# One matmul for the second norm's sums, two own transposes, the first norm read from PSUM, the bias sum on GpSimd, and another order of the first loads

## The chip, the cores and the metric

The kernel runs on the 8 cores of one Trainium2 chip. Every core runs the same program on its own arrangement of the same 32 images. The metric is the device time of the slowest core in microseconds. The kernel before takes 577.54 us (median of 3 runs, 577.17 to 578.09).

TensorE does the matmuls and transposes, VectorE (DVE) elementwise work and reductions, ScalarE (ACT) activations and copies out of PSUM, GpSimd (POOL) elementwise work in SBUF. SyncE (SP) issues all DMAs.

## The reference

The input is 32 images of 32 x 32 tokens with 192 channels. Two residual blocks follow each other:

```python
def _gn(v, G=32, eps=1e-05):                 # mean and variance of a group: 1024 tokens x 6 channels
    g = v.reshape(B_, H_, W_, G, C_ // G)
    m = jnp.mean(g, axis=(1, 2, 4), keepdims=True)
    s = jnp.var(g, axis=(1, 2, 4), keepdims=True)
    return ((g - m) / jnp.sqrt(s + eps)).reshape(v.shape)

x = x + _L0_conv_ref(_gn(x), ...)            # 4 experts, the best 2 of each token, exact GELU
x = x + _L1_conv_ref(_gn(x), ...)            # two layers of spiking neurons

# inside _L0_conv_ref
    logits = jnp.einsum('bsc,ec->bse', xt, router_w) + router_b
    ...
    hmid = jax.nn.gelu(jnp.einsum('bsc,ehc->bseh', xt, fc1_w) + fc1_b, approximate=False)
    hw = hmid * combine[..., None]
    out = jnp.einsum('bseh,ech->bsc', hw, fc2_w) + jnp.einsum('bse,ec->bsc', combine, fc2_b)

# inside _L1_conv_ref: the 32 images are the steps of a recurrence
    h = jnp.einsum('tbnd,hd->tbnh', x, W1) + b1
    s1 = lif_multistep(h)                    # v = v + (x - v) / 2; s = v >= 1; v = v * (1 - s)
    y = jnp.einsum('tbnh,dh->tbnd', s1, W2) + b2
    s2 = lif_multistep(y)
```

## The kernel before

Each core computes the first block and the statistics of the second norm for all 32 images and all 1024 tokens. Of the second block it computes only its own 128 tokens of each image. An image is eight tiles of 128 tokens, worked on in four pairs.

The program of each engine is written out by hand: a loop over iterations `i`, each cut into nine slots. In iteration `i` the image `i` is in the expert layer's first matmul (`fc1`, slots 0 to 3), the image `i-1` is transposed and goes through the second (`transposes`, `fc2`, slots 4 to 8), and the image `i-2` ends its second norm. The statistics of the first norm are taken two images ahead (`channel_stats(i + 2, ...)`, slots 1 and 2). The spiking block works on groups of two images. Its pieces are put into slots by `lif_plan`: in every second iteration (called A here) stand the three units of its first matmul (`lif1`), in the others (called B) the first half of its second matmul and the outputs of both images (`second`, B's slots 1 and 6).

What the change touches:

- Second norm. ACT squares `x1` and DVE sums the squares of each half of the tiles (`sums_of_squares`, L673). POOL adds tiles together (`sums_of_tiles`, L965 and L968), and DVE sums its result (`sums_of_values`, L678, slot 0 of the next iteration). TensorE adds over the partitions (`group_norm2`, L385: two matmuls of 64 columns), and DVE picks each channel's group (`pick_groups2`, L684) and sums (`means2`, L692).
- Own tokens. Three transposes (L394 to L396) put them into `misc_ps`: channels 0 to 127, channels 64 to 191, and channels 128 to 191 once more over rows 0 to 63. The doubled rows later hold the high and the low part of a value split in two.
- First norm. DVE copies four numbers out of PSUM (`read_groups1`, L652, slot 6), multiplies (L657) and adds (L661) in slot 7 and bounds (L666) in slot 8. POOL takes the root (L930, L932), and ACT normalizes (L511) two full images' halves, for the next image.
- Second bias. DVE computes `carry2 = 0.5 v2 + half_b2` (L813) ahead of each output, then the potential (L819), the new state (L824) and the result (L827).
- POOL's order in an iteration: the root of the second norm (L938), the eight multiplications `mixed = gelu * weight` (`mix`, L954), `sums_of_tiles`, the root of the first norm. `mix` waits for the expert weights, which DVE writes in slot 5 (L774) right behind the residual of the first pair (L787).
- Start. SP issues the first loads in one list; the third image (`load_cols(3)`) stands behind the weights of the second block. ACT splits those weights into high and low parts at the ends of iterations 0, 1 and 2 (`weights_high`), and POOL takes the low parts (`weights_low`). DVE sets a row of ones in each of the four `xT` buffers.

## Time and profile before

| | |
|---|---|
| median of 3 runs | 577.54 us (577.17 to 578.09) |
| the profiled execution | 579.19 us |
| its spans, core 0 to 7 | 575.0, 574.0, 571.3, 576.7, 572.3, 577.4, 571.1, 573.4 us |
| core shown (slowest) | core 5, span 577.4 us |
| PE busy | 558.7 us, 97% |
| DVE busy | 521.2 us, 90% |
| ACT busy | 367.8 us, 64% |
| POOL busy | 313.6 us, 54% |
| DMA | 56.18 MB, 97 GB/s over the span |

An instruction's busy time begins where the one before it still ends, so an engine with a full queue shows starts that lie closer together than the durations; the step from start to start is what an instruction costs in a queue. TensorE shows one float32 matmul as two records, a float32 transpose as one. Spans of POOL are rough. Iteration A's first `lif1` unit marks a pair of images; thirteen pairs from 76.83 to 508.81 us are alike.

### The profile page before, as it was taken

The page shows a single profiled execution, that of the slowest core. Times are in us where ns is not written, and L with a number is a line of the kernel's source. Part 1 is how long each engine was busy: PE and PEld are TensorE (multiplying, and loading weights), DVE is VectorE, ACT ScalarE, POOL GpSimd, SP SyncE. Part 2 cuts the span into 40 slices and gives each one's busy share as a digit, 9 for nine tenths or more (in the row PEclk, how much of TensorE's full clock was granted, in tenths as well). Part 3 has the DMA queues.
Part 4 walks back from the last instruction along what each step waited for, and adds up shares of the span by engine and source line. Part 5 has one row for each costly group of instructions (what it writes and reads, how often), then busy time and mean ns, then how long its engine had stood idle before and what let it go on. Part 6 is the DMA issues. An engine that isn't in the chain of part 4 may idle for free.

```text
span 577.4 us, 12304 instructions; the slowest of 8 cores (571.1 to 577.4 us)
## 1 busy us (share of the span) xinstructions
PE 558.7 (97%) x3838; PEld 546.5 (95%) x3838; DVE 521.2 (90%) x1703; ACT 367.8 (64%) x927; POOL 313.6 (54%) x492
## 2 busy tenths in 40 slices
PE   6889999999999999999999999999999999999995
PEld 6779999999999999999999999999999999999895
DVE  5648899999999999999999999999999999979776
ACT  2456775777767576776757667775757777675641
POOL 1327746675555567655556766555566655555620
PEclk8779999999999999999999999999999999999998
DMA  8933334423234343313434331333434132121000
GB/s 219 211 86 111 110 110 111 124 64 83 90 110 124 111 124 87 98 51 111 124 110 124 108 105 36 103 118 109 124 110 125 58 80 98 55 69 62 9 8 20
DMA packets 15740, 56.18 MB, mean 97 GB/s; under 512 B 2743, under 2 KB 8252, under 8 KB 12604
## 3 DMA queue, kind: packets, MB, share of 16 engines
q1 hardware_dynamic: 15676, 55.40, 33.9%
q8 instruction: 31, 0.51, 0.4%
q14 instruction: 33, 0.27, 0.2%
HBM read 52.25 MB, written 3.15 MB: 96 GB/s over the span
## 4 chain that ended last, share of the span: by engine, by line
PE 86%; DVE 4%; SPq 3%; DMA 2%; issue 2%; POOL 1%; ACT 1%; POOLq 0%; DVEq 0%
PE f_ps L374 15%; PE f_ps L375 14%; PE f_ps L334 13%; PE f_ps L336 13%; PE lif_ps L420 9%; PE lif_ps L436 7%; PE t_ps L360 4%; PE t_ps L361 4%; SPq L305 2%; DMA xT<-x_cols 2%; PE misc_ps L385 2%; PE f_ps L420 2%; POOL mixed L954 1%; DVE bn L631 1%; PE misc_ps L394 1%
## 5 line engine op out<-in xcount | busy, mean ns | idle before, releaser
L954 POOL TENSOR_TENSOR mixed<-gelu,mixed 128x192 f32<-128x192 f32 x256 | 138.2, 572 | 27.1 <-DVE mixed L774 27.0
L334 PE MATMUL f_ps<-fc_w,xT 96*128 96x196 f32 x512 | 130.5, 336 | 3.9 <-ACT xT L511 2.2
L374 PE MATMUL f_ps<-fc_main,hT_main 128*128 128x192 f32 x512 | 130.0, 335 | 0.6 <-ACT hT_tail L522 0.3
L336 PE MATMUL f_ps<-fc_w,xT 97*128 97x196 f32 x512 | 129.2, 333 | 0.0
L375 PE MATMUL f_ps<-fc_tail,hT_tail 68*128 68x192 f32 x512 | 125.9, 327 | 0.0
L938 POOL TENSOR_TENSOR rstd<-var,minus_half 128x2 f32<-128x2 f32 x32 | 22.4, 701 | 187.4 <-DVE var L705 187.4
L334 PEld LDWEIGHTS f_ps<-fc_w,xT 96*128 96x128 f32 x512 | 90.9, 193 | 5.5 <-ACT gelu L506 2.8
L336 PEld LDWEIGHTS f_ps<-fc_w,xT 97*128 97x128 f32 x512 | 93.1, 193 | 0.0
L375 PEld LDWEIGHTS f_ps<-fc_tail,hT_tail 68*128 68x128 f32 x512 | 91.0, 191 | 0.0
L631 DVE BATCH_NORM_STATS2 bn<-xT 96x6 f32<-96x512 f32 x128 | 79.9, 676 | 11.0 <-DMA xT<-x_cols 11.0
L374 PEld LDWEIGHTS f_ps<-fc_main,hT_main 128*128 128x128 f32 x512 | 84.3, 191 | 4.1 <-issue 3.3
L511 ACT ACTIVATE xT<-xT,shift,rstd 96x1024 f32<-96x1024 f32 x64 | 79.5, 1244 | 9.5 <-POOL shift L932 9.5
L787 DVE TENSOR_TENSOR x<-f_ps,xs 128x384 f32<-128x384 f32 x128 | 70.3, 550 | 16.4 <-PE f_ps L375 16.3
L965 POOL TENSOR_TENSOR halves<-x 128x384 f32<-128x384 f32 x64 | 76.8, 1218 | 4.4 <-DVE x L787 4.4
L530 ACT ACTIVATE squares<-x 128x768 f32<-128x768 f32 x64 | 54.2, 847 | 28.3 <-DVE x L787 28.2
L505 ACT ACTIVATE logits<-f_ps 128x8 f32<-128x8 f32 x128 | 22.3, 174 | 76.9 <-PE f_ps L336 76.9
L506 ACT ACTIVATE gelu<-f_ps 128x384 f32<-128x384 f32 x128 | 62.2, 487 | 0.0
L360 PE MATMUL t_ps<-ident,mixed 128*128 128x128 f32 x256 | 61.5, 273 | 0.0
L361 PE MATMUL t_ps<-ident,mixed 128*68 128x128 f32 x256 | 61.3, 273 | 0.0
L673 DVE TENSOR_REDUCE sums<-squares 128x32 f32<-128x768 f32 x64 | 59.1, 944 | 0.5
L521 ACT ACTIVATE hT_main<-t_ps 128x256 f32<-128x256 f32 x128 | 48.8, 382 | 12.3 <-PE t_ps L361 12.1
L436 PE MATMUL lif_ps<-w_parts,spikes 128*128 128x192 f32 x384 | 51.6, 284 | 3.0 <-DVE spikes L805 3.0
(103 smaller groups left out, 1131.6 us busy)
## 6 DMA issues: line engine op xcount, KB each, us to landing
xT<-x_cols SPq DMA_DIRECT2D x32, 768.0 KB, 7.4
xs<-x_rows SPq DMA_DIRECT2D x32, 768.0 KB, 4.8
out<-result SPq DMA_DIRECT2D x32, 96.0 KB, 4.3
w_raw<-w_t SPq DMA_DIRECT2D x1, 576.0 KB
u<-w_t SPq DMA_DIRECT2D x1, 384.0 KB
u<-w_t SPq DMA_DIRECT2D x2, 192.0 KB
fc_w<-fc_cat SPq DMA_DIRECT2D x2, 73.5 KB
fc_main<-fc_rows SPq DMA_DIRECT2D x1, 96.0 KB
```

The lines of the kernel that those rows point to most:

```text
L334: nc.tensor.matmul(f1_out[p % 2][:, a, :], cols[0:CUT, 0, tile], fc1_w[0:CUT, 0, :], start=True, stop=False)
L336: last = nc.tensor.matmul(f1_out[p % 2][:, a, :], cols[:, 1, tile], fc1_w[:, 1, :], start=False, stop=True)
L360: nc.tensor.transpose(bank[:, P * a:P * a + P], tile[:, 0:P], ident[:])
L361: last = nc.tensor.transpose(bank[0:TAIL + E, 2 * P + P * a:2 * P + P * a + P], tile[:, P:CE], ident[:])
L374: nc.tensor.matmul(f2_out[p % 2][:, a, :], hT_main[:, tile], fc2_main[:], start=True, stop=False)
L375: last = nc.tensor.matmul(f2_out[p % 2][:, a, :], hT_tail[:, tile], fc2_tail[:], start=False, stop=True)
L436: last = nc.tensor.matmul(lif_ps[:, 0:C], spikes[:, m, n, :], w2_parts[:, m, part, :], start=m == 0 and part == 0, stop=m == M - 1 and par ...
L511: last = nc.scalar.activation(place, place, ACT.Identity, bias=shift1[:, g:g + 1], scale=rstd1[:, g:g + 1])
L631: last = nc.vector.bn_stats(bn1[:, g, h, :], cols[0:CUT, g, half])
L787: nc.vector.tensor_tensor(x1[:, tiles, :], f2_out[p % 2], xs[t % ROW_RING][:, tiles, :], ALU.add)\
L954: last = nc.gpsimd.tensor_tensor(mixed[i % 2][:, j, 0:C].rearrange("p (e u) -> p e u", e=E), gelu[i % 2][:, j, :].rearrange("p (e u) -> p ...
L965: nc.gpsimd.tensor_tensor(halves[:, 2 * h:2 * h + 2, :], x1[:, PAIRS * h:PAIRS * h + 2, :], x1[:, PAIRS * h + 2:PAIRS * h + 4, :], ALU.add)
```

## The change

The second norm's sums are one matmul of 128 columns, and the two halves are added behind it: `picked2` has twice the elements, and `means2` sums over two axes. The third own transpose is gone; the low part is written to the rows 0 to 63. The first norm's square and variance read PSUM, all in slot 6. POOL computes `carry2 = v2 + b2` without the factor, and DVE's potential takes the factor in. POOL sets the rows of ones. SP's list is ordered otherwise: image 0 in two halves, then the first weights, images 1 and 2, `fc2`, rows 0, image 3, rows 1, and last the second block's weights. Image 0 is normalized in two halves of its tokens. Image 1 is normalized one slot earlier. Six more warm-up matmuls stand behind `fc1(0, 3)`. ACT's work on the second block's weights is at the ends of iterations 1 and 2.

```diff
-            load_cols(0)
+            sp.dma_start(xT[0][0:CUT, 0, :], x_cols[0][:, 0, :]).then_inc(first_cols, 16)
+            sp.dma_start(xT[0][0:CUT, 1, :], x_cols[0][:, 1, :]).then_inc(cols_loaded[0], 16)
             for dst, src in (
...
-                (ident[:], identity), (gmask[:], group_mask),
             ):
                 sp.dma_start(dst, src).then_inc(first_in, 16)
             load_cols(1)
             load_cols(2)
+            for dst, src in (
+                (ident[:], identity), (gmask[:], group_mask),
+                (fc2_main[:], fc2_rows[0:P]), (fc2_tail[0:TAIL], fc2_rows[P:C]), (fc2_tail[TAIL:TAIL + E], fc2_b),
+            ):
+                sp.dma_start(dst, src).then_inc(fc2_in, 16)
             load_rows(0)
+            load_cols(3)
+            load_rows(1)
...
-                for h in range(2):
-                    last = nc.tensor.matmul(misc_ps[:, 0:2 * GROUPS], ones[:],
-                                            sums2[:, h, :, :].rearrange("p k g -> p (k g)"), start=h == 0, stop=h == 1)
-                last.then_inc(gn2_done, 1)
+                nc.tensor.matmul(misc_ps[:, 0:4 * GROUPS], ones[:], sums2[:].rearrange("p h k g -> p (h k g)"),
+                                 start=True, stop=True).then_inc(gn2_done, 1)
...
-                nc.tensor.transpose(misc_ps[:, P:2 * P], x1[:, 0, C - P:C], ident[:])
-                nc.tensor.transpose(misc_ps[0:TAIL, P:2 * P], x1[:, 0, P:C], ident[:]).then_inc(x1T_written, 1)
+                nc.tensor.transpose(misc_ps[:, P:2 * P], x1[:, 0, C - P:C], ident[:]).then_inc(x1T_written, 1)
...
+                    if (i, slot) == (0, 3):
+                        warm_up(WARM_UP // 2, lif_ps)
...
+            def normalize_first():
+                act.wait_ge(rstd1_ready, 1)
+                for h in range(2):
+                    for g in range(2):
+                        place = xT[0][0:CUT, g, S // 2 * h:S // 2 * h + S // 2]
+                        last = nc.scalar.activation(place, place, ACT.Identity, bias=shift1[:, g:g + 1],
+                                                    scale=rstd1[:, g:g + 1])
+                    last.then_inc(first_xhat if h == 0 else xhat_ready, 1)
...
-                    if slot == 8 and 0 <= i < 3:
-                        weights_high(i)
+                    if (i, slot) == (1, 8):
+                        weights_high(0)
+                    if (i, slot) == (2, 8):
+                        weights_high(1)
+                        weights_high(2)
...
-                nc.vector.tensor_copy(gstat1[:], gn1_out.rearrange("p (g k) -> p g k", g=2))\
-                    .then_inc(gn1_read, 1)
+                means = gn1_out.rearrange("p (g k) -> p g k", g=2)[:, :, 0]
+                land("gmean1", nc.vector.tensor_copy(gmean1[:], means))
...
+                land("square1", nc.vector.tensor_tensor(square1[:], means, gmean1[:], ALU.mult))
...
+                nc.vector.scalar_tensor_tensor(var1[:], gn1_out.rearrange("p (g k) -> p g k", g=2)[:, :, 1], -GN_EPS,
+                                               square1[:], ALU.add, ALU.add).then_inc(gn1_read, 1)
...
+                nc.vector.tensor_tensor(picked2[:].rearrange("p m h k g -> p m (h k) g"),
+                                        sums.to_broadcast([P, 2, 4, GROUPS]),
+                                        gmask[:].unsqueeze(2).to_broadcast([P, 2, 4, GROUPS]), ALU.mult)\
...
-                land("stat2", nc.vector.tensor_reduce(stat2[:], picked2[:], AX.X, ALU.add))
+                land("stat2", nc.vector.tensor_reduce(stat2[:], picked2[:].rearrange("p m h k g -> p m k h g"),
+                                                       AX.XY, ALU.add))
...
-                land("carry2", nc.vector.scalar_tensor_tensor(carry2[:], v2[:], 0.5, half_b2[:], ALU.mult, ALU.add))
...
-                nc.vector.tensor_tensor(u2[:], lif_ps[:, 0:C], carry2[:], ALU.add).then_inc(y_read, 1)
+                nc.vector.scalar_tensor_tensor(u2[:], carry2[:], 0.5, lif_ps[:, 0:C], ALU.mult, ALU.add)\
+                    .then_inc(y_read, 1)
...
+                nc.gpsimd.tensor_tensor(carry2[:], v2[:], b2_rows[:], ALU.add).then_inc(carry2_ready, 1)
...
             for i in range(-2, ITERATIONS):
+                if i == 4:
+                    second_carry(0)
+                second_carries(i, range(0, 4))
                 if 0 <= i - 2 < T:
                     inverse_root2(i - 2)
                 if 0 <= i < T:
                     mix(i)
+                second_carries(i, range(4, SLOTS))
                 if 0 <= i - 1 < T:
                     sums_of_tiles(i - 1)
                 if i + 2 < T:
                     inverse_root1(i + 2)
-                if i in (1, 2):
-                    weights_low(i - 1)
+                if i in (2, 3):
+                    weights_low(i - 2)
```

`second_carries(i, slots)` issues, for each output of the plan in these slots of iteration `i`, the carry of the image after it; each waits for `v2_ready` of the image.

POOL, an iteration B, before (`mixed` is the product with the expert weights, `halves` the sums of tiles):

```order
L938 TENSOR_TENSOR rstd<-var,minus_half 128x2 [waits normed,var2_ready]
L940 TENSOR_TENSOR shift<-stat,rstd 128x2
L954 TENSOR_TENSOR mixed<-gelu,mixed 128x192 [waits mix_ready]
L954 TENSOR_TENSOR mixed<-gelu,mixed 128x192 x7
L965 TENSOR_TENSOR halves<-x 128x384 [waits x1_ready,sums_ready]
L965 TENSOR_TENSOR halves<-x 128x384 [waits x1_ready]
L968 TENSOR_TENSOR halves<-halves 128x384
```

The same place in the changed kernel, with the lines of the changed file:

```order
L960 TENSOR_TENSOR rstd<-var,minus_half 128x2 [waits normed,var2_ready]
L962 TENSOR_TENSOR shift<-stat,rstd 128x2
L976 TENSOR_TENSOR mixed<-gelu,mixed 128x192 [waits mix_ready]
L976 TENSOR_TENSOR mixed<-gelu,mixed 128x192 x7
L999 TENSOR_TENSOR carry<-v,b_rows 128x192 [waits v2_ready]
L987 TENSOR_TENSOR halves<-x 128x384 [waits x1_ready,sums_ready]
L987 TENSOR_TENSOR halves<-x 128x384 [waits x1_ready]
L990 TENSOR_TENSOR halves<-halves 128x384
```

In B the carry of slot 6's image stands between `mixed` and `halves`. The carry of slot 1's image stands ahead of `rstd`, and in A there is none.

ACT at the end of iteration 2 before, where `w_parts` is the high part of the second block's second weights, and `logits` and `gelu` read the first matmul's result:

```order
L530 ACTIVATE squares<-x 128x768 [waits sums_ready,x1_ready]
L496 ACTIVATE w_parts<-w_raw 128x6x192 [waits halved]
L505 ACTIVATE logits<-f_ps 128x8 [waits mixed_ready,mix_ready,fc1_done]
L506 ACTIVATE gelu<-f_ps 128x384
L505 ACTIVATE logits<-f_ps 128x8 [waits fc1_done]
```

And now:

```order
L552 ACTIVATE squares<-x 128x768 [waits sums_ready,x1_ready]
L506 ACTIVATE w_raw<-w_raw 128x1152
L509 ACTIVATE w_parts<-w_raw 128x6x192 [waits halved]
L518 ACTIVATE logits<-f_ps 128x8 [waits mixed_ready,mix_ready,fc1_done]
L519 ACTIVATE gelu<-f_ps 128x384
```

The halving of `w_raw` stood at the end of iteration 0, and now stands here, ahead of iteration 3's first GELU.

## Rows read from the trace of the kernel before

**Rows 1.** The page, chain that ended last: shares of the span by engine.

```profile
PE 86%; DVE 4%; SPq 3%; DMA 2%; issue 2%; POOL 1%; ACT 1%; POOLq 0%; DVEq 0%
```

**Rows 2.** Pairs of images: stretch, length, busy of PE, PEld, DVE, ACT, POOL, clock, DMA.

```profile
242.91:276.08 33.17, 33.17 (x234) 32.58 (x233) 32.06 (x107) 22.52 (x57) 19.42 (x31) 1.00 0.35 104
276.08:309.48 33.40, 33.30 (x234) 32.67 (x233) 32.38 (x107) 22.51 (x57) 19.44 (x31) 1.00 0.34 100
...
sum 431.98, PE 431.72 PEld 424.15 DVE 417.27 ACT 292.75 POOL 251.57; mean PE 33.21 PEld 32.63 DVE 32.10 ACT 22.52 POOL 19.35
```

**Rows 3.** Timeline of PE: start, duration, line, tiles, records.

```profile
248.79 0.56 PE L385 MATMUL misc_ps<-sums,ones 128*128 128x64 f32 x4
249.16 0.36 PE L420 MATMUL lif_ps<-x1n,w_hi 128*128 128x256 f32 x1
...
255.41 0.27 PE L394 MATMUL misc_ps<-ident,x 128*128 128x128 f32 x1
255.52 0.27 PE L395 MATMUL misc_ps<-ident,x 128*128 128x128 f32 x1
```

**Rows 4.** Chain of waits in the pair from 442.23: start, us, what.

```profile
452.27 1.56 POOL mixed L954 x3
...
460.94 0.03 DVE sums L678
...
469.77 0.56 PE f_ps L374 x2
```

**Rows 5.** Timeline of POOL, one iteration A and one B.

```profile
252.93 4.68 POOL L954 TENSOR_TENSOR mixed<-gelu,mixed 128x192 f32<-128x192 f32 x8 [0.65 <-DVE mixed L774]
...
270.27 4.14 POOL L954 TENSOR_TENSOR mixed<-gelu,mixed 128x192 f32<-128x192 f32 x8
274.37 2.40 POOL L965 TENSOR_TENSOR halves<-x 128x384 f32<-128x384 f32 x2
```

**Rows 6.** Timeline of DVE around these.

```profile
248.99 0.56 DVE L796 SCALAR_TENSOR_TENSOR u<-v,u 128x384 f32<-128x384 f32 x1
249.65 0.18 DVE L739 TENSOR_SCALAR denom_e<-tanh 128x32 f32<-128x32 f32 x1
...
262.71 0.34 DVE L813 SCALAR_TENSOR_TENSOR carry<-v,half_b 128x192 f32<-128x192 f32 x1
...
277.95 0.55 DVE L678 TENSOR_REDUCE sums<-halves 128x32 f32<-128x384 f32 x1 [0.20 <-POOL halves L968]
```

**Rows 7.** DVE by line: count, busy us, mean ns, idle us ahead and releaser.

```profile
L787 DVE TENSOR_TENSOR x<-f_ps,xs 128x384 f32<-128x384 f32 x128 | 70.3, 550 | 16.4 <-PE f_ps L375 16.3
L657 DVE TENSOR_TENSOR square<-gstat 96x2 f32<-96x2 f32 x32 | 13.4, 419 | 0.1
L684 DVE TENSOR_TENSOR picked<-misc_ps,gmask 128x128 f32<-128x128 f32 x32 | 9.0, 281 | 0.3 <-PE misc_ps L385 0.3
L692 DVE TENSOR_REDUCE stat<-picked 128x4 f32<-128x128 f32 x32 | 7.3, 230 | 0.1
L652 DVE COPY gstat<-f_ps 96x4 f32<-96x4 f32 x32 | 4.7, 147 | 2.2 <-PE f_ps L348 2.2
```

**Rows 8.** Core 5, start of the program: windows (PE alone), POOL, DVE, PE.

```profile
23.00:33.00 10.00, 9.50 (x29) 0.50 0.92 211
...
25.12 3.75 POOL L954 TENSOR_TENSOR mixed<-gelu,mixed 128x192 f32<-128x192 f32 x8 [6.38 <-DVE mixed L774]
...
34.73 2.47 DVE L631 BATCH_NORM_STATS2 bn<-xT 96x6 f32<-96x512 f32 x4 [7.22 <-DMA xT<-x_cols]
...
43.78 0.27 PE L394 MATMUL misc_ps<-ident,x 128*128 128x128 f32 x1
```

**Rows 9.** Core 2, the same stretch: first transpose and first own transpose.

```profile
30.12 0.27 PE L360 MATMUL t_ps<-ident,mixed 128*128 128x128 f32 x1
...
36.59 0.27 PE L394 MATMUL misc_ps<-ident,x 128*128 128x128 f32 x1
```

**Rows 10.** Timeline of ACT in iteration 2's end, core 5.

```profile
61.42 1.15 ACT L496 ACTIVATE w_parts<-w_raw 128x1152 fp32r<-128x1152 f32 x1
```

More of the change, by code:

```diff
@@ L438, in lif2, with warm_up @@
                 last.then_inc(lif2_done, 1)
[L441 removed]
+            def warm_up(count, bank=t_ps[1]):
                 for _ in range(count):
[L443 removed]
+                    nc.tensor.matmul(bank[:, 0:P], ones[:], ones[:], start=True, stop=True)
             pe.wait_ge(ones_set, 1)
@@ L591, in _ @@
                         out_of_psum(t, slot - 3)
-                    earlier = 2 if i == 0 else 0
-                    if slot in (4 - earlier, 5 - earlier) and 0 <= i + 1 < T:
+                    earlier = 3 if i == 0 else 0
+                    if (i, slot) == (-1, 4):
+                        normalize_first()
+                    if slot in (4 - earlier, 5 - earlier) and 1 <= i + 1 < T:
                         normalize(i + 1, slot + earlier - 4)
@@ L924, in _ @@
             fence()
+            for r in range(COL_RING):
+                last = nc.gpsimd.memset(xT[r][CUT:CUT + 1, 1, :], 1.0)
+            last.then_inc(rows_set, 1)
+            fence()
             def inverse_root1(i):
```

100 lines of the change are left out of this document (51 added, 49 removed).

## The prediction

> **What bounds the kernel now.** The page's chain of waits comes first: 86% of the span is TensorE [rows 1]. Taken alone, that says that each matmul removed comes back in full. The windows over pairs of images show how regular this is: 33.2 us a pair, TensorE busy throughout, VectorE for 32.1 us [rows 2]. VectorE has 1.1 us to spare in 33, so the next question is what ends when TensorE gets faster.
>
> The one pair that is longer, 33.40 instead of 33.17, answers it [rows 2]. The other long pair starts at 442.23, and there the chain leaves TensorE: it goes through GpSimd's `mixed` from 452.27, the sums of `halves` on VectorE at 460.94, and comes back to TensorE at 469.77 in `fc2` [rows 4]. A small delay on that way made the whole pair longer, so that way has next to no slack. I follow it as a loop. VectorE's expert weights release `mixed`, which had waited 0.65 us for them [rows 5]; `mixed` and `halves` run without a gap on GpSimd [rows 5]; VectorE waits 0.20 us for `halves` [rows 6] and then works in one piece up to the next expert weights. The only slack I find in a pair is in iteration A: L796 starts at 248.99 and takes 0.56, so L739 could start at about 249.47, as starts come some 0.08 ahead of the end before them; it starts at 249.65, held by ScalarE's tanh, which stands behind copies that wait for TensorE [rows 6]. That is 0.17 us. The VectorE and GpSimd loop is 33.03 us long by itself, TensorE's 33.2. A gain on TensorE alone is worth 0.17 us a pair, whatever its size.
>
> **The steady pairs, part by part.** *TensorE.* The four records of the second norm take 0.37 us from start to start of what follows [rows 3]. A record with 128 columns steps by 0.11 [rows 3], so two take 0.22: 0.15 less per image. The own transpose is 0.11 less. Together 0.26 per image, 0.52 a pair, and by the paragraph above hidden, unless the loop shortens too.
>
> *The second norm on VectorE.* `picked` and `stat` read twice the elements. From 192 elements in 0.34 [rows 6] to 384 in 0.55 [rows 7] is 1.1 ns an element; 128 more cost 0.14, I take 0.135. Both instructions stand between the tanh and the expert weights, in the loop: 0.27 per image, 0.54 a pair. From below 0, if the broadcast reads are limited by something else than elements (0.28 and 0.23 for 128 [rows 7] speak against it); from above 0.56, another 0.28 each.
>
> *The carry.* VectorE loses 0.34 to 0.38 us at L813 twice a pair [rows 6]. The one in B's slot 1 stands in the loop's VectorE part: 0.38 less. The one in slot 6 stands beside GpSimd's `mixed`, so its time is not on the way. On GpSimd the same carry lies free in slot 1, where GpSimd idles, but in slot 6 it stands between `mixed` and `halves`, and VectorE's sum waits for `halves`. Its cost is that of one instruction of 128x192: `mixed` takes 3.75 us for eight at the start [rows 8], 0.47 each. The bounds are 0.3 (half of a `halves` step of 1.2 [rows 5], less what overlaps) and 0.82, as contended ones get longer: eight take 4.14 and 4.68 [rows 5] beside VectorE.
>
> *First norm from PSUM.* L657 takes 0.42 us on two elements, the copy of four out of PSUM 0.15 [rows 7]. Two such steps get some 0.2 us shorter each, 0.4 per image. Nothing waits for them: VectorE is ahead of `halves` there. So 0 on the path. The read of PSUM is later released to `fc2`'s last pair; that is 0.4 us later in VectorE's queue, with L813's 0.3 gone ahead of it, and I take 0. The Trainium skill (SBUF — State Buffer, Who interferes with whom) says that a VectorE instruction with two SBUF inputs and a GpSimd instruction that reads SBUF block each other for a whole instruction. L657's 0.42 against L652's 0.15 agrees. The same rule speaks against the change elsewhere: the new carry on GpSimd reads two tiles, and blocks, or is blocked by, VectorE's instructions beside it. What that would give is rival 3.
>
> *Sum of a pair.* 33.03 + 0.54 (second norm) - 0.38 (carry in slot 1) + 0.47 (carry in slot 6) - 0.10 (B's `mixed` is 0.39 longer than the undisturbed one, and L813 is one of the VectorE instructions beside it; a quarter of that) = 33.56. The mixed loop, which goes through TensorE between B's `fc2` and A's tanh, was 33.2 and gets 0.54 - 0.38 - 0.11: 33.25. I take 33.5, 0.3 more than before. Bounds: 33.0 with both doubtful costs at their lowest, 33.9 at their highest. Thirteen pairs: +3.9 us (-2.6 to +9).
>
> **The start.** Core 5 is slowest because its fourth image comes late: VectorE waits 7.22 us for it [rows 8]. Its own transpose of image 0 starts at 43.78 [rows 8], core 2's at 36.59 [rows 9]. In the new order this image stands ahead of the second block's weights and biases in SP's list, so the wait goes. What is late next is `mixed` of image 0. It needs the last GELU of image 0, and that hangs on image 1's arrival, at most half a microsecond earlier. So `mixed` still ends at 25.12 + 3.75 = 28.9 [rows 8]. From first transpose to own transpose core 2 needs 6.47 [rows 9]: 35.5 at best. In core 5 the granted clock was 0.50 (1.2 GHz) for the 10 us from 23, 9.5 of them busy [rows 8]; TensorE had idled ahead of it, waiting for image 1 to be normalized. The six warm-up matmuls fill that stretch, but the earlier start of image 0 leaves an idle stretch of about 2 us ahead of image 1. I charge 2 us for a low clock: 37.5, a gain of 6.3 (3 to 8.3).
>
> *Beside it.* TensorE's savings count before the spiking block runs: three own transposes, two second norms, -0.6. ScalarE's halving of `w_raw` costs what its like does, 1.15 [rows 10], now ahead of iteration 3's first GELU; TensorE waited there already, so all of it shows: +1.15. At the other end of iteration 0, where it stood, the wait is covered by `mixed`. The last images run like a pair (+0.2), and VectorE loses two carries ahead of the last spikes, with the longer second norm against it: -0.4.
>
> **Sum.** -6.3 - 0.6 + 1.15 + 3.9 + 0.2 - 0.4 = -2.05. The profiled execution took 579.19 us (span 577.4, so 1.8 lie outside it) and gets to 577.1. The median of the runs is 1.65 lower than the profiled one: 577.54 - 2.05 = 575.5.
>
> **Rivals.**
> 1. *The loop doesn't lengthen.* The carry on GpSimd falls into time gained by less blocking, and the wide instructions cost less than by element. For it: VectorE loses 0.8 us of work in A and B beside GpSimd. Against it: `mixed` and `halves` have no gap. Pairs of 33.1 give -1.3 instead of +3.9: 570.3.
> 2. *TensorE bounds alone*, and each record removed comes back. For it: 86% of the chain [rows 1]. Against it: rows 4 and 5. Pairs of 33.2 - 0.52 give -6.8 instead of +3.9: 564.8.
> 3. *GpSimd becomes the bound, slower than before.* One mechanism: the carry between `mixed` and `halves` in B, longer by blocking, with VectorE's sum behind it. It decides from where a pair gets 0.57 us longer, which takes back 7.4 of the start's gains; at 33.9 a pair it is +9 instead of +3.9: 580.6. For it: 4.14 and 4.68 for eight beside VectorE, 3.75 alone. Against it: VectorE arrives earlier and has time.
> 4. *The start gives little.* The clock falls in the new idle stretch, or the loads contend among eight cores. With 2 us instead of 6.3: 579.8.
>
> **How the numbers follow.** Forecast 0.46, with its own range 573.5 to 577.8; rival 1 0.22; rival 2 0.07; rival 3 0.16; rival 4 0.09. A difference of 0.2% (1.15 us) is what a measurement of this kernel can tell from none, so faster means under 576.4. Of the forecast's 0.46 I give 0.29 to faster, 0.13 to the same, 0.04 to slower; rivals 1 and 2 are faster, 3 slower, 4 mostly slower. That is 0.58, 0.16, 0.26. The range takes in rival 1 and half of rival 3: 569 to 581.5.
>
> **What would show it.** The pair's length in the windows (33.5; 33.1 or 32.7 for rivals 1 and 2). VectorE's idle time ahead of the sum of `halves` in B, about 1 us or more instead of 0.2. TensorE idle in steady state ahead of `fc2`, some 0.8 us a pair. `picked` at 0.41 and `stat` at 0.36 us, GpSimd's carry at 0.5. The first own transpose at 37.5 in all cores, and no wait for the fourth image. A wait of 1.5 us for the GELU in iteration 3. The forecast is wrong if the pair is below 33.2 or the first own transpose stays above 40.

## The result, and the profile after

The changed kernel is slower: 583.66 us (median of 4 runs, 581.17 to 584.7) against 577.36 us for the kernel before on the same chip (4 runs), a ratio of 1.011 with a 95% interval from 1.008 to 1.014. The forecast was 575.5 us in a range of 569.0 to 581.5, so even its upper end was too low. The profiled execution took 583.67 us, the one of before 579.19: by the two traces 4.5 us are to be explained. One of the seven executions of narrow_norm (below) took 599.24 us, in a slower state that some executions of any program on all cores show, and its ratio is worked out without it.

The page of core 4, the slowest: busy time of each engine, then the chain of waits by engine.

```profile
PE 552.1 (95%) x3754; PEld 538.0 (92%) x3754; DVE 505.5 (87%) x1667; ACT 366.2 (63%) x928; POOL 337.6 (58%) x528
...
POOL 33%; issue 23%; PE 17%; DVE 17%; POOLq 8%; ACT 2%; DVEq 0%
```

Before, TensorE held 86% of the chain [rows 1]. Now GpSimd, an engine that is busy for 58% of the span, holds a third of it. The busy shares alone tell nothing of this.

Three marks in the program, the same in both kernels, show where the time is: the first `lif1` matmul, the first `lif1` matmul of the last group of two images (called the last pair here; images 30 and 31 follow as groups of one), and the end. The first of them in the timeline of TensorE, core 4:

```profile
71.42 0.36 PE L430 MATMUL lif_ps<-x1n,w_hi 128*128 128x256 f32 x1 [0.34 <-DVE x1n L745]
```

| | before, core 5 | after, core 4 | difference | forecast |
|---|---|---|---|---|
| start to first `lif1` | 76.83 | 71.42 | -5.4 | -5.75 |
| the pairs between | 464.1 | 471.4 | +7.3 | +4.1 |
| from the last pair's first `lif1` to the end | 36.4 | 39.1 | +2.7 | -0.4 |

The start gave nearly what it should. The pairs took back 7.3 us where 4.1 were forecast, and the end cost 2.7 us where a gain of 0.4 was forecast. Two pairs of core 4 in the windows; the columns are those of [rows 2]:

```profile
239.93:273.71 33.78, 32.87 (x228) 32.10 (x227) 31.18 (x105) 22.42 (x57) 20.74 (x33) 1.00 0.34 101
273.71:307.50 33.79, 32.87 (x228) 32.10 (x228) 31.19 (x105) 22.42 (x57) 20.74 (x33) 1.00 0.34 100
```

A pair is 33.79 us, and now all engines are idle in it: TensorE for 0.9 us, VectorE for 2.6, GpSimd for 13. No engine is full, so a loop across engines sets the length. VectorE's and GpSimd's waits between 110 and 540 us of core 4 (waiting line, releaser, us in total, times, longest):

```profile
DVE sums L709 <- POOL halves L990: 28.0, 24, 1.2
...
POOL carry L999 <- DVE v L850: 26.9, 13, 2.1
```

VectorE waits 1.2 us for GpSimd's `halves` in each image, where it waited 0.2 us in one of two [rows 6]. GpSimd's timeline of core 4 shows what stands in the way, from the end of an iteration B through an iteration A into the next B:

```profile
269.70 2.60 POOL L976 TENSOR_TENSOR mixed<-gelu,mixed 128x192 f32<-128x192 f32 x5
272.26 0.77 POOL L999 TENSOR_TENSOR carry<-v,b_rows 128x192 f32<-128x192 f32 x1
272.99 2.16 POOL L987 TENSOR_TENSOR halves<-x 128x384 f32<-128x384 f32 x2
...
284.55 5.28 POOL L976 TENSOR_TENSOR mixed<-gelu,mixed 128x192 f32<-128x192 f32 x8 [0.65 <-DVE mixed L807]
289.79 2.45 POOL L987 TENSOR_TENSOR halves<-x 128x384 f32<-128x384 f32 x2
292.38 0.99 POOL L990 TENSOR_TENSOR halves<-halves 128x384 f32<-128x384 f32 x1
...
296.54 0.65 POOL L999 TENSOR_TENSOR carry<-v,b_rows 128x192 f32<-128x192 f32 x1 [2.07 <-DVE v L850]
```

Two things are to be seen. The carry of slot 6 (272.26) takes 0.77 us between `mixed` and `halves`, in the way. The carry of slot 1 (296.54) waits 2.07 us for VectorE's `v`, and costs nothing, since GpSimd has nothing else to do there. And in A, where no carry stands in the way, the eight `mixed` take 5.28 us; they took 4.68 [rows 5].

**The loop, cut into four ways.** I read the loop from start to start of two VectorE instructions, the expert weights (L807, L774 before) and the sum of `halves` (L709, L678 before). The way from weights to sum leads over GpSimd, the way from sum to the next weights over VectorE alone. Each number is a mean over the stretch from 230 to 400 us of one core (of before_carry the least and the most among the eight); their sum is the pair. The last column says how long VectorE waits for `fc2` beside A's `mixed`.

| kernel | A, over GpSimd | A to B, VectorE | B, over GpSimd | B to A, VectorE | pair | waits for `fc2` in A |
|---|---|---|---|---|---|---|
| before | 8.78 | 8.56 | 7.94 | 7.94 | 33.2 | 0.55 |
| after | 9.11 | 8.44 | 8.27 | 8.01 | 33.8 | 0 |
| late_carry | 9.11 | 8.44 | 7.71 | 8.21 | 33.5 | 0 to 0.2 |
| carry_vector | 9.11 | 8.83 | 7.88 | 8.09 | 33.9 | 0.1 to 0.2 |
| narrow_norm | 9.11 | 8.17 | 8.29 | 7.75 | 33.3 | 0 to 0.2 |
| first_norm_sbuf | 8.77 | 8.44 | 8.35 | 8.01 | 33.6 | 0 |
| before_carry | 8.88 to 9.09 | 8.17 | 8.35 | 7.70 | 33.1 to 33.3 | 0.2 |
| before_wide | 8.79 | 8.83 | 7.94 | 8.21 | 33.8 | 0 to 0.2 |
| before_psum | 8.78 | 8.56 | 7.83 | 7.93 | 33.1 | 0.55 |
| before_own | 8.78 | 8.57 | 7.89 | 7.94 | 33.2 | 0.55 |
| late_narrow | 8.78 | 8.17 | 7.73 | 7.95 | 32.6 | 0.57 |
| late_narrow_whi | 8.78 | 8.17 | 7.74 | 7.94 | 32.6 | 0.6 |
| late_narrow_sbuf_whi | 8.78 | 8.17 | 7.79 | 7.94 | 32.7 | 0.6 |
| late_sbuf_whi | 8.79 | 8.45 | 7.79 | 8.20 | 33.2 | 0 to 0.2 |

From before to after, 0.61 us: +0.33 in A, -0.12 on the way to B, +0.33 in B, +0.07 on the way back.

### The profile page after: what moved, and what is told of

The parts are those of the page before. It is cut to its first block, busy times and chain, and to the rows that moved or that the text cites. A ratio compares the mean times of both kernels' runs of the same rounds, so it can differ in the third digit from the quotient of the medians.

```text
span 581.9 us, 12140 instructions; the slowest of 8 cores (577.3 to 581.9 us)
## 1 busy us (share of the span) xinstructions
PE 552.1 (95%) x3754; PEld 538.0 (92%) x3754; DVE 505.5 (87%) x1667; ACT 366.2 (63%) x928; POOL 337.6 (58%) x528
## 3 DMA queue, kind: packets, MB, share of 16 engines
q1 hardware_dynamic: 15788, 55.40, 33.3%
## 4 chain that ended last, share of the span: by engine, by line
POOL 33%; issue 23%; PE 17%; DVE 17%; POOLq 8%; ACT 2%; DVEq 0%
POOL mixed L976 19%; POOLq L936 8%; POOL halves L987 7%; DVE bn L661 4%; POOL halves L990 4%; PE f_ps L387 3%; PE f_ps L388 3%; PE f_ps L347 2%; PE f_ps L430 2%; PE f_ps L349 2%; DVE x L820 2%; PE lif_ps L448 1%; POOL carry L999 1%; DVE u L829 1%; PE lif_ps L430 1%
## 5 line engine op out<-in xcount | busy, mean ns | idle before, releaser
L976 POOL TENSOR_TENSOR mixed<-gelu,mixed 128x192 f32<-128x192 f32 x256 | 144.4, 597 | 19.0 <-DVE mixed L807 19.0
L347 PE MATMUL f_ps<-fc_w,xT 96*128 96x196 f32 x512 | 128.9, 332 | 3.4 <-ACT gelu L519 3.4
L349 PE MATMUL f_ps<-fc_w,xT 97*128 97x196 f32 x512 | 127.9, 330 | 0.0
L524 ACT ACTIVATE xT<-xT,shift,rstd 96x1024 f32<-96x1024 f32 x62 | 76.9, 1240 | 0.0
L552 ACT ACTIVATE squares<-x 128x768 f32<-128x768 f32 x64 | 54.0, 844 | 34.6 <-DVE x L820 33.2
L987 POOL TENSOR_TENSOR halves<-x 128x384 f32<-128x384 f32 x64 | 72.3, 1148 | 3.9 <-DVE x L820 3.9
```

Source lines behind the costliest of these rows:

```text
L347: nc.tensor.matmul(f1_out[p % 2][:, a, :], cols[0:CUT, 0, tile], fc1_w[0:CUT, 0, :], start=True, stop=False)
L349: last = nc.tensor.matmul(f1_out[p % 2][:, a, :], cols[:, 1, tile], fc1_w[:, 1, :], start=False, stop=True)
L524: last = nc.scalar.activation(place, place, ACT.Identity, bias=shift1[:, g:g + 1], scale=rstd1[:, g:g + 1])
L976: last = nc.gpsimd.tensor_tensor(mixed[i % 2][:, j, 0:C].rearrange("p (e u) -> p e u", e=E), gelu[i % 2][:, j, :].rearrange("p (e u) -> p ...
L987: nc.gpsimd.tensor_tensor(halves[:, 2 * h:2 * h + 2, :], x1[:, PAIRS * h:PAIRS * h + 2, :], x1[:, PAIRS * h + 2:PAIRS * h + 4, :], ALU.add)
```

## The experiments

Four questions: is the carry in slot 6 the loss, is it the wide second norm, why is A longer, and is TensorE a bound at all. Further runs ask what a kernel without these losses takes. Beside experiments 1 to 4 the kernel before took 578.7 us (16 runs), beside 5, 6, 9 and 10 it took 579.0 (7 runs), beside the other four 579.2 (7 runs).

**1. late_carry**: GpSimd's carry of slot 6 goes behind the first norm's shift.

```diff
-                second_carries(i, range(4, SLOTS))
                 if 0 <= i - 1 < T:
                     sums_of_tiles(i - 1)
                 if i + 2 < T:
                     inverse_root1(i + 2)
+                second_carries(i, range(4, SLOTS))
```

> The changed kernel with one edit: GpSimd's second carry of a pair stands behind halves and the first norm's shift instead of between mixed and halves. Theory 1 (a pair of 33.80 us is the loop of VectorE and GpSimd, and 0.33 of its extra 0.61 us is this carry of 0.73 us, less 0.40 us by which mixed and halves around it got shorter): the pair gets 0.33 us shorter, 33.45 to 33.5, and the whole some 4 us, 579 to 580. Theory 2 (the loop is set by VectorE's wider instructions of the second norm, and GpSimd has time): the pair stays at 33.8, VectorE's wait for halves in B goes from 1.2 to about 0.5 us.

Measured: pair 33.47, 577.26 us (10 runs), a ratio of 0.996 (0.994 to 0.998) to before. Theory 1 holds and theory 2 falls. The carry is gone from the way, in its new place it is shorter than the 0.77 it took ahead of `halves`, and VectorE's wait for `halves` in B is back at 0.2 us. GpSimd in B, core 0:

```profile
266.98 3.98 POOL L976 TENSOR_TENSOR mixed<-gelu,mixed 128x192 f32<-128x192 f32 x8
270.93 2.33 POOL L987 TENSOR_TENSOR halves<-x 128x384 f32<-128x384 f32 x2
273.40 1.00 POOL L990 TENSOR_TENSOR halves<-halves 128x384 f32<-128x384 f32 x1
...
275.34 0.59 POOL L999 TENSOR_TENSOR carry<-v,b_rows 128x192 f32<-128x192 f32 x1
```

B's way is 0.56 us shorter, the pair only 0.36 (33.83 to 33.47): the way back is 0.20 longer, as VectorE now has to wait for the tanh again, as it did before [rows 6]. The total fell more than the pairs give, as the end is 1.7 us shorter too (below).

**2. carry_vector**: both carries back on VectorE, at the old place.

```diff
+                    for piece in seconds:
+                        second_carry(*piece)      # nc.vector.tensor_tensor(carry2, v2, b2_rows, add)
                     for piece in chains:
                         chain_potentials(*piece)
```

> The changed kernel with both carries back on VectorE, where they stood before. Theory 1: B's way over GpSimd gets 0.33 us shorter, and the carry of slot 1 puts 0.38 us back on VectorE between sum of halves and expert weights, so the pair stays at 33.75 to 33.9: the move of the carries as a whole costs nothing, the second norm and mixed in A make the loss. Rival (the carry on GpSimd is the whole loss, as it keeps GpSimd and VectorE from each other): the pair is back at 33.2 to 33.4.

Measured: pair 33.9, one time of 583.8 us. Theory 1 holds: 0.39 us less in B, 0.39 more on the way from A to B. As the change places them, the two carries on GpSimd gain nothing: one gains what the other loses.

**3. narrow_norm**: two matmuls of 64 columns, `picked` and `stat` over 128 elements, as before.

```diff
-                nc.tensor.matmul(misc_ps[:, 0:4 * GROUPS], ones[:], sums2[:]..., start=True, stop=True)
+                for h in range(2):
+                    last = nc.tensor.matmul(misc_ps[:, 0:2 * GROUPS], ones[:], sums2[:, h, :, :]...,
+                                            start=h == 0, stop=h == 1)
```

> The changed kernel with the second norm as it was: two matmuls of 64 columns, picked and stat over 128 elements. Theory 1: each of the four instructions is 0.13 us shorter and stands in the loop between sum of halves and expert weights, so the pair is 0.50 us shorter, 33.3, and the whole 6.5 us, 577. Theory 2 of another kind (GpSimd alone bounds: VectorE arrives earlier, waits longer for halves): the pair stays at 33.8.

Measured: pair 33.3, 575.14 us (7 runs), 0.994 (0.991 to 0.997) of before. The forecast of theory 1 to the tenth: 0.27 less on the way to B, 0.26 less on the way back. VectorE did not wait longer for `halves` instead, since GpSimd starts when VectorE's weights are there: an earlier VectorE moves the whole loop.

**4. first_norm_sbuf**: the first norm's four numbers are copied to SBUF, and square and variance read the copy. Both, and the bound, also go back to the slots that they had before (7 and 8 instead of 6 and 7), so the edit takes back source and place together.

```diff
-                land("gmean1", nc.vector.tensor_copy(gmean1[:], means))
+                nc.vector.tensor_copy(gstat1[:], gn1_out...).then_inc(gn1_read, 1)
...
-                land("square1", nc.vector.tensor_tensor(square1[:], means, gmean1[:], ALU.mult))
+                land("square1", nc.vector.tensor_tensor(square1[:], gstat1[:, :, 0], gstat1[:, :, 0], ALU.mult))
```

> The changed kernel with the first norm's square and variance read from a copy in SBUF, as before. Theory 1 (mixed of A takes 5.27 us instead of 4.68 because VectorE, freed of two slow instructions, puts a v and a part of spikes more beside it): mixed of A falls to 4.7 to 4.9, and the pair to 33.4 to 33.6. Rival (mixed is longer for another reason, TensorE being ahead so that VectorE no longer waits 0.55 us for fc2 beside it): mixed of A stays at 5.2 to 5.3, and the pair at 33.8 or longer.

Measured: pair 33.6, one time of 580.08 us. The pair is what theory 1 said, but its reason is wrong in one half: `mixed` stayed at 5.27 us. What got shorter stands behind it. GpSimd's single instructions in A, first of the changed kernel (core 4), then of this one (core 7, with VectorE's `u` behind them):

```profile
288.74 1.09 POOL L976 TENSOR_TENSOR mixed<-gelu,mixed 128x192 f32<-128x192 f32 x1
289.79 1.00 POOL L987 TENSOR_TENSOR halves<-x 128x384 f32<-128x384 f32 x1
290.75 1.48 POOL L987 TENSOR_TENSOR halves<-x 128x384 f32<-128x384 f32 x1
```

```profile
253.59 1.09 POOL L976 TENSOR_TENSOR mixed<-gelu,mixed 128x192 f32<-128x192 f32 x1
254.64 1.01 POOL L987 TENSOR_TENSOR halves<-x 128x384 f32<-128x384 f32 x1
255.61 1.00 POOL L987 TENSOR_TENSOR halves<-x 128x384 f32<-128x384 f32 x1
256.75 1.14 POOL L990 TENSOR_TENSOR halves<-halves 128x384 f32<-128x384 f32 x1
...
256.45 0.57 DVE L828 SCALAR_TENSOR_TENSOR u<-v,u 128x384 f32<-128x384 f32 x1
```

One `halves` takes 1.00 us or 1.48. The question is which VectorE instruction lies beside the longer one. VectorE of the changed kernel:

```profile
288.71 0.54 DVE L837 SCALAR_TENSOR_TENSOR v<-u 128x384 f32<-128x384 f32 x1
289.18 0.41 DVE L838 TENSOR_SCALAR spikes<-u 128x384 fp32r<-128x384 f32 x1
...
289.97 0.93 DVE L704 TENSOR_REDUCE sums<-squares 128x32 f32<-128x768 f32 x1
290.83 0.54 DVE L829 SCALAR_TENSOR_TENSOR u<-v,u 128x384 f32<-128x384 f32 x1
```

`u` (290.83, 0.54 us) lies in the second `halves`, which is 0.48 longer. `v` and `spikes` lie in the last `mixed`, which takes 1.09 instead of 0.50. The 0.93 us of `sums` lie beside a `halves` of 1.00, so they cost it nothing. In first_norm_sbuf `u` starts at 256.45, when the second `halves` is nearly done: 0.16 us of it lie beside that one, 0.14 in the gap behind it, and the rest beside the last `halves`, which takes 1.14 instead of 0.99. So `u` costs GpSimd 0.15 us there and not 0.48. Counted from the start of `mixed`, `u` comes after 6.28 us in the changed kernel and after 7.04 here. So the first norm as the change has it brings `u` 0.76 us forward, onto the start of GpSimd's second `halves`. The Trainium skill (SBUF — State Buffer, Who interferes with whom) says that an instruction of VectorE with two SBUF inputs and one of GpSimd that reads SBUF exclude each other for the whole instruction, and that a reduction on VectorE never does so. By that rule, the traces agree: 0.48 us for a `u` of 0.54, nothing for a `sums` of 0.93.

**5. before_carry**: the kernel before with GpSimd's carries alone, placed as in the changed kernel.

```diff
+                second_carries(i, range(0, 4))
                 if 0 <= i - 2 < T:
                     inverse_root2(i - 2)
                 if 0 <= i < T:
                     mix(i)
+                second_carries(i, range(4, SLOTS))
```

> The kernel before with one part of the change: both second carries on GpSimd, in slot 6 between mixed and halves. Theory (the move of the carries is a wash: 0.38 us less on VectorE after the sum of halves of A, 0.33 more on GpSimd in B; the loss lies in the wide second norm, and in A, where VectorE's u falls on halves): the pair stays within 0.1 of 33.2 us. Rival (the carry on GpSimd makes the loss): 33.6 to 33.8.

Measured: 33.3 us in core 5, 33.1 in core 6, one time of 581.72 us. The theory holds for the pairs: 464.1 us between the marks in core 5, as before. A's way changes from pair to pair within a core, 8.81 or 9.16 us; experiment 7 comes back to it. The 581.72 come from its end: the slowest core has 39.0 us behind the last pair's first `lif1`, with the clock low. That was in no expectation of mine, and is taken up under the end.

**6. before_wide**: the kernel before with the wide second norm alone (the reverse of experiment 3's diff).

> The kernel before with one part of the change: one matmul of 128 columns for the second norm, picked and stat over 256 elements. Theory: four instructions longer by 0.13 us in the loop of VectorE and GpSimd, less the 0.17 us that VectorE waited for the tanh: the pair goes from 33.2 to 33.5 to 33.7 us. Rival (TensorE is the bound, as the chain of waits says, and gets 0.30 shorter): 32.9 to 33.2.

Measured: pair 33.76, a little above the 33.5 to 33.7 expected, one time of 585.09 us, more than any run of the changed kernel. 0.27 on the way to B and 0.26 on the way back; A and B over GpSimd stay as they were. TensorE has two records less for each image and nothing comes back. This one part costs nearly as much as the pairs lose as a whole, 0.53 of 0.61 us.

**7. before_psum**: the kernel before with the first norm read from PSUM alone (the reverse of experiment 4's diff).

> The kernel before with one part of the change: the first norm's square and variance read PSUM. Theory (two small VectorE instructions get 0.6 us shorter, VectorE comes to its u earlier and this falls on GpSimd's second halves in A, as between first_norm_sbuf with 8.77 us and the changed kernel with 9.11): A's way from expert weights to the sum of halves goes from 8.78 to about 9.1, the pair from 33.2 to 33.3 to 33.5. Rival (fewer SBUF reads of VectorE beside GpSimd, so less blocking): 32.9 to 33.2.

Measured: pair 33.1 to 33.2, A's way 8.78, one time of 578.3 us. My theory fell here: A's way didn't get longer, and the pair lies in the rival's range, as B's way is up to 0.1 us shorter. What differs from the pair after / first_norm_sbuf is a wait of VectorE beside A's `mixed`: here, as before, VectorE waits 0.55 us for `fc2`. `u` still comes 0.3 us earlier than in the kernel before, 7.0 us behind the expert weights instead of 7.3. But now it starts when GpSimd's second `halves` has been running for 0.54 us, and it is `u` that gets longer, while `halves` stays at 1.00 (core 5):

```profile
258.54 1.00 POOL L963 TENSOR_TENSOR halves<-x 128x384 f32<-128x384 f32 x1
...
259.08 0.88 DVE L797 SCALAR_TENSOR_TENSOR u<-v,u 128x384 f32<-128x384 f32 x1
```

The four combinations are all in the table: with the wait of 0.55 us, 8.78 from PSUM and 8.78 from SBUF (late_narrow, late_narrow_sbuf_whi); with 0.2 us or none, 9.11 from PSUM and 8.77 to 8.79 from SBUF (after, first_norm_sbuf, late_sbuf_whi). Of these four only one has the cost. But they aren't the whole rule: before_carry has the first norm from SBUF, and its A's way is 9.2 us in 17 of 40 iterations (230 to 400 us, all eight cores) and 8.8 in the others. What goes with the cost in all fourteen kernels is the place of `u`: 9.1 to 9.2 us wherever it starts 6.5 us behind the expert weights, 8.8 wherever it starts 7.0 to 7.4 us behind them.

**8. before_own**: the kernel before with two own transposes alone.

```diff
-                nc.tensor.transpose(misc_ps[:, P:2 * P], x1[:, 0, C - P:C], ident[:])
-                nc.tensor.transpose(misc_ps[0:TAIL, P:2 * P], x1[:, 0, P:C], ident[:]).then_inc(x1T_written, 1)
+                nc.tensor.transpose(misc_ps[:, P:2 * P], x1[:, 0, C - P:C], ident[:]).then_inc(x1T_written, 1)
```

> The kernel before with one part of the change: two own transposes instead of three, 0.22 us a pair less on TensorE. Theory (the pair of 33.2 us is already set by the loop of VectorE and GpSimd, and TensorE, busy by its records, has 0.6 us to spare, as it does the same in 32.6 in late_narrow): the pair stays within 0.1 of 33.2. Rival (TensorE is the bound): 33.0.

Measured: pair 33.19, one time of 579.15 us. TensorE's gain is worth 0.04 us a pair (463.1 to 463.6 us between the marks in the eight cores, 463.8 to 464.1 before, over 14 pairs). TensorE wasn't the bound.

**9. late_narrow**: the edits of experiments 1 and 3 together.

> The changed kernel with two edits: GpSimd's carry of slot 6 behind halves and the first norm's shift, and the second norm as before. Theory: by the measured stretches of the loop (9.11 in A, 8.17, 7.71 in B, 7.71) it is 32.7 us, less than TensorE needs (33.2 less 0.22 for the own transposes), so the pair is 33.0 to 33.1 and TensorE bounds again; the whole 3 us less than narrow_norm on the same chip, 572. Rival (the two edits overlap, as each puts the wait elsewhere): 33.3, as narrow_norm alone.

Measured: pair 32.6, 566.29 us (4 runs), 0.978 (0.975 to 0.981) of before. That is better than either theory. One edit gave 0.36 us a pair, the other 0.52, both give 1.20. What lies beyond their sum is A's way at 8.78 again (0.33). With the loop short enough TensorE is no longer ahead, VectorE waits for `fc2` again, and `v` and `spikes` miss the last `mixed`. Core 5: two pairs in the windows, then VectorE's wait and GpSimd's `mixed` in A.

```profile
234.10:266.67 32.57, 32.57 (x233) 32.40 (x231) 31.20 (x105) 22.34 (x57) 20.41 (x33) 1.00 0.37 104
266.67:299.29 32.62, 32.62 (x233) 32.43 (x231) 31.24 (x105) 22.32 (x57) 20.42 (x33) 1.00 0.36 104
...
245.16 0.56 DVE L820 TENSOR_TENSOR x<-f_ps,xs 128x384 f32<-128x384 f32 x1 [0.57 <-PE f_ps L388]
...
244.20 4.68 POOL L976 TENSOR_TENSOR mixed<-gelu,mixed 128x192 f32<-128x192 f32 x8 [0.65 <-DVE mixed L807]
```

TensorE is busy all the time in a pair of 32.6 us, as it was in a pair of 33.2 [rows 2], with the same matmuls but two transposes of 0.11 us. So "busy throughout" before held 0.4 us of slack that the records don't show. The Trainium skill (Perfetto Trace Analysis, Identifying the Most-Contended Engine) says that the busy share of the matmuls is no good measure of how near TensorE is to its limit; the two pairs agree.

**10. late_narrow_whi**: a third edit, for the start. ScalarE writes the high part of w2 an iteration later than the halving, GpSimd its low part in the idle time of iteration 4.

```diff
                     if (i, slot) == (2, 8):
                         weights_high(1)
+                    if (i, slot) == (3, 8):
                         weights_high(2)
...
                 if i == 4:
+                    weights_low(1)
                     second_carry(0)
...
-                if i in (2, 3):
-                    weights_low(i - 2)
+                if i == 2:
+                    weights_low(0)
```

> late_narrow with a third edit: ScalarE writes the high part of w2 behind iteration 3 instead of iteration 2, directly behind the halving, and GpSimd its low part at the start of iteration 4. Theory (TensorE's wait of 1.6 us for the GELU of iteration 3 is what lets the granted clock fall to 0.50 for some 3.4 us in about half of the cores, at 1.65 us each): the wait gets 1.1 us shorter, the clock stays at 1.00 in all cores between 54 and 62 us, the first expansion of the spiking block starts at 66 to 68 us in all cores, and the whole is 2.5 us less than late_narrow. Rival (the clock falls in iteration 3 for another reason): only the 1.1 us come back, and some cores still show 0.79 there.

Measured: 564.02 us (4 runs), 0.975 (0.972 to 0.978) of before, 2.3 us less than late_narrow on the same chip; the first `lif1` at 67.5 to 69.3 us. The clock in two windows behind 54 us (PE busy, PEld, DVE, ACT, POOL, granted clock), first core 4 of the changed kernel, then core 5 of this one:

```profile
54.00:58.00 4.00, 2.45 (x9) 2.16 (x8) 2.88 (x6) 2.20 (x6) 3.71 (x6) 0.77 0.95 297
58.00:62.00 4.00, 3.92 (x22) 3.70 (x22) 1.29 (x12) 1.74 (x7) 1.68 (x1) 0.81 0.40 98
```

```profile
54.00:58.00 4.00, 4.00 (x28) 3.97 (x28) 3.67 (x9) 1.98 (x7) 3.86 (x5) 1.00 0.99 309
58.00:62.00 4.00, 4.00 (x28) 3.70 (x26) 3.95 (x24) 2.67 (x7) 1.43 (x2) 1.00 0.03 6
```

TensorE's wait for iteration 3's first GELU, in the same two cores (in the kernel before, core 5, it was 0.36 us):

```profile
55.84 0.78 PE L347 MATMUL f_ps<-fc_w,xT 96*128 96x196 f32 x2 [1.55 <-ACT gelu L519]
```

```profile
53.93 0.60 PE L347 MATMUL f_ps<-fc_w,xT 96*128 96x196 f32 x2 [0.36 <-ACT gelu L521]
```

In 22 of the 48 cores of the six kernels with this wait the clock is low in the stretch behind it. In the three kernels with the third edit, where the wait is 0.36 us, it is 1.00 in all 24. The shorter wait itself gives little, and the first `lif1` comes later than the 66 to 68 us expected: in the cores of late_narrow whose clock stayed at 1.00 it starts 34.0 us behind the first own transpose, here 33.8, as TensorE now waits 0.6 us right ahead of it. So nearly all of the 2.3 us is the clock.

**11. late_sbuf_whi**: late_narrow_whi with the wide second norm and the first norm's copy in SBUF.

> late_narrow_whi with the second norm of the changed kernel (wide) and the first norm's copy in SBUF: the wide norm in a kernel without GpSimd's carry in the way. Theory: the sum of the measured stretches, 8.77 in A, 8.44, 7.72 in B, 8.0 to 8.2, is 32.95 to 33.15 us a pair, 0.35 to 0.5 more than late_narrow_whi (32.6), though TensorE has two records less for each image. Rival (wide costs only where GpSimd is late): 32.6.

Measured: pair 33.2, one time of 572.55 us. That is 0.6 us more than late_narrow_whi, a tenth more than expected. Against late_narrow_sbuf_whi (experiment 12), which differs by the wide norm alone, it is 0.55, nearly all of it on the two ways of VectorE (8.45 and 8.20 against 8.17 and 7.94). The rival falls.

**12. late_narrow_sbuf_whi**: late_narrow_whi with the first norm from SBUF.

> late_narrow_whi with the first norm's square and variance from SBUF. Theory: where TensorE is not ahead of VectorE (late_narrow_whi: VectorE waits 0.55 us for fc2 in A, and the way over GpSimd is 8.78 already), the PSUM reads cost nothing and give nothing: 32.6 us a pair, the same time within 0.3%. Rival (the slower SBUF form hinders GpSimd, as the port rule says): 32.8 or more.

Measured: pair 32.69, 564.72 us (4 runs), 0.976 (0.972 to 0.979) of before. The same as late_narrow_whi within what can be told, as theory said; between the marks it is 0.6 us longer.

**The end.** TensorE's idle time ahead of the last pair's first `lif1`, in the changed kernel (core 4) and in late_narrow_whi (core 5):

```profile
542.80 0.36 PE L430 MATMUL f_ps<-x1n,w_hi 128*128 128x256 f32 x1 [1.89 <-issue]
```

```profile
524.42 0.36 PE L432 MATMUL f_ps<-x1n,w_hi 128*128 128x256 f32 x1 [1.35 <-issue]
```

The profile names no releaser, but this matmul needs both low parts that VectorE writes, and it starts at the end of the second of them. VectorE's two low parts, with GpSimd's `halves` beside them, in the same order of kernels:

```profile
540.49 1.07 DVE L744 TENSOR_TENSOR x1n_lo<-x1T,x1n 128x256 fp32r<-128x256 f32 x1
541.58 1.12 DVE L745 TENSOR_TENSOR x1n<-x1T,x1n 64x256 fp32r<-64x256 f32 x1
...
540.29 2.13 POOL L987 TENSOR_TENSOR halves<-x 128x384 f32<-128x384 f32 x2
```

```profile
522.75 0.43 DVE L745 TENSOR_TENSOR x1n_lo<-x1T,x1n 128x256 fp32r<-128x256 f32 x1
523.20 1.12 DVE L746 TENSOR_TENSOR x1n<-x1T,x1n 64x256 fp32r<-64x256 f32 x1
...
521.88 2.15 POOL L988 TENSOR_TENSOR halves<-x 128x384 f32<-128x384 f32 x2
```

With the carry ahead of it, the first `halves` starts 0.2 us before VectorE's first low part and holds it up, 1.07 us instead of 0.43. Without the carry it starts 0.87 us before, and the low part slips in between the two `halves`. The kernels with GpSimd's carry between `mixed` and `halves` (after, narrow_norm, first_norm_sbuf, before_carry) have 1.8 to 1.9 us here, the other ten 1.3 to 1.4. Among these is late_carry, which differs from the changed kernel by the place of the carry alone. And only with the long wait does the clock fall behind it: in 11 of 32 cores, in none of the 80 others. Where it falls, the last stretch takes 39.0 us instead of 37.3 (in the changed kernel):

```profile
540.00:545.00 5.00, 3.11 (x22) 2.87 (x21) 4.96 (x6) 3.12 (x8) 3.43 (x4) 0.92 0.02 5
545.00:550.00 5.00, 5.00 (x29) 4.85 (x28) 1.95 (x8) 1.58 (x5) 0.56 (x1) 0.74 0.00 0
```

These are two windows of core 4 of the changed kernel. In its profiled execution the five cores with a low clock in iteration 3 are those with a low clock here, so the slowest of eight has both.

## Why the prediction was wrong, point by point

The change was forecast at -2.05 us, and the two profiles differ by +4.5. Of the 6.6 us between, 3.2 lie in the pairs, 3.1 in the end and 0.3 in the start. Two terms of the sum failed: A's way over GpSimd, put at 0, and the end, put at -0.4.

**The chain of waits and the loop.** Read rightly: the kernel before is set by the loop of VectorE and GpSimd, and TensorE's savings alone return 0.04 us a pair (before_own). That TensorE needs 33.2 us was wrong; it does the same but two transposes in 32.6 (late_narrow). This did no harm to the forecast of the changed kernel, but hid what a better one could reach, and made rival 2's price too small.

**The second norm, +0.54 a pair.** Right: 0.53 alone (before_wide), 0.53 from the other side (narrow_norm). The estimate of 1.1 ns an element held: `picked` takes 413 ns and `stat` 357, forecast 0.41 and 0.36 us.

**The carry of slot 1, -0.38.** Right: -0.39 (carry_vector 8.83 to the changed kernel's 8.44).

**The carry of slot 6, +0.47 - 0.10.** The sum is nearly right, +0.33 in B, but both terms are off: the instruction takes 0.77 us, not 0.47, and what `mixed` and `halves` get back is 0.4, not 0.1. I had its price from `mixed`, whose step is 0.47; the carry reads two full tiles. In other places it took 0.59 (late_carry) and 0.65 (slot 1); that VectorE beside it makes the difference was not tested. Rival 3 named this mechanism and this place. Its pair of 33.9 us is near the 33.8 measured, but that is half luck: as much of the excess comes from A's way, where no carry stands.

**A over GpSimd, 0.** This is the step that failed in the pairs, as the prediction put it: "First norm from PSUM ... Nothing waits for them: VectorE is ahead of `halves` there. So 0 on the path." It measured +0.33 us. With the first norm as before the pair is 33.6 (first_norm_sbuf), close to the 33.5 forecast. The argument looked at who waits for the two instructions, and not at what VectorE runs into when it is early. Being early, it puts `v`, `spikes` and `u` on GpSimd's `mixed` and `halves`, and GpSimd is on the path. In this kernel it takes two changes at once: the first norm's shorter instructions, and the vanished wait for `fc2`; with that wait the first norm from PSUM costs nothing (before_psum). The prediction had the second within reach: it forecast TensorE idle of 0.8 us a pair (0.9 measured), so it could have asked what becomes of VectorE's waits for TensorE.

**The start, -5.75.** -5.4, by errors that cancel, so luck. The first own transpose starts at 33.7 to 35.5 us in the eight cores, not at 37.5: I had charged 2 us for a low clock ahead of image 1, and the clock stays at 1.00 from 22 us up to iteration 3. In the slowest cores that is a gain of 8.3 us instead of 6.3. The wait for the GELU of iteration 3, behind the halving of `w_raw`, came as named, 1.55 us; it was 0.36 before, so it costs 1.2, and I had 1.15. What I had no term for is the clock behind it, which falls in five of eight cores and costs 1.65 us. These three make -5.4 already, so nothing is seen of the 0.6 us that TensorE's savings were to give here.

**The end, -0.4.** This is the other step that failed: it is +2.7 in the slowest core. I had counted two carries off VectorE, and had not followed the same carry in the last images, where it moves `halves` onto VectorE's low part and makes TensorE wait 1.89 us instead of 1.35; the clock falls behind that wait. The clock is worth 1.7 of the 2.7. The other 1.0 stays open: the longer wait itself lies ahead of the mark, and late_carry, without that wait, takes 37.3 us as well; carry_vector takes 36.9 at most, and the kernel before 35.9 to 37.0, by core.

**The base.** The profiles differ by 4.5 us, the medians by 6.3: the profiled execution of before was 1.65 us above the median of its first three runs. Likely its slowest core waited longer for the fourth image than in other executions, and so left more to gain at the start; this was not measured.

**Signs that had been named.** VectorE's idle time ahead of B's sum of `halves`: 1.17 us, "about 1 us or more". TensorE's idle time: 0.9, of which 0.4 lie ahead of `fc2` and the rest ahead of a matmul of the first norm's statistics. No wait for the fourth image: none. The wait for the GELU: 1.55. These came as forecast. The pair's length was 33.8 instead of 33.5, GpSimd's carry took 0.65 and 0.77 instead of 0.5, and the first own transpose came 2 us or more earlier than named. Neither of the two signs that were to tell of a wrong forecast showed up, as they watched for too short a pair or too late a start, not for A or the end.

The better version is late_narrow_whi at 564.0 us: the new start, the carries on GpSimd with slot 6's behind `halves`, two own transposes, and the second norm as before. It has 15 us less than the kernel before on its chip, 8.1 of them between the marks. The two ways that the carries touch got 0.6 us a pair shorter (8.56 to 8.17, 7.94 to 7.74); as no run moves the carries to these places alone, how much of the 0.2 in B is theirs isn't shown.

## What to carry to other kernels

Before an instruction moves to an engine with idle time, look at what stands behind it in that engine's queue: 0.77 us in front of the work that VectorE waits for cost all that the move gained, the same instruction behind that work cost nothing in the pairs. An engine that gets earlier isn't free either where its instructions hold up those of the engine on the path: cut the loop into ways, and ask for each what the earlier engine now lies beside. Trading two matmuls for longer VectorE reads is a loss where VectorE stands in the loop, however full TensorE looks.

## What the hardware showed that I had not expected

GpSimd's `mixed` of 128x192 took 0.50, 0.82 or 1.09 us, its `halves` of 128x384 1.00, 1.48 or 1.59, by what VectorE did beside them. Which of the two is held up goes by which is running: a `u` of VectorE that started together with `halves` (0.08 us behind it) made `halves` 0.48 longer, one that started 0.54 us behind it was itself 0.34 longer and left `halves` at 1.00. So making VectorE's `u` earlier cost nothing in one kernel (before_psum, 0.3 us earlier) and 0.33 us in another (after, 0.76 us earlier than in first_norm_sbuf).

The low clock behind a wait of TensorE differs from core to core: the same 1.55 us in the same kernel led to it in five cores and not in three, and what decides between them was not followed up. As the slowest core counts, one low core is enough, and each of the six kernels with that wait had at least three. It cost 1.65 us, in two cores of late_narrow 2.8, more than the wait itself, 1.2.
